# Indirect transfers of 128 rows in place of 125, in a four-layer graph network

## The chip, the cores and the metric

The kernel runs on one core of a Trainium2 chip. The metric is the device time of one execution in microseconds (us). Engines: PE is TensorE, DVE is VectorE, ACT is ScalarE, POOL is GpSimd, SP is SyncE, which here only issues plain transfers.

## The reference

`x` is 50000 x 256, with 12500 edges `src`, `dst`, an edge weight and eight attributes each. Four graph layers, each as `x = layernorm(x + layer(x))`:

```python
# L0 (GIN)        h = (1 + eps) * x + segment_sum(weight * x[dst], src);  two linear layers with batch norm and relu
# L1 (GAT)        e = exp(-leaky_relu(a1 . h[src] + a2 . h[dst]));  elu(elu(segment_sum(e * h[dst], src) / segment_sum(e, src)))
# L2 (attention)  softmax over the edges of one dst of k[src] . q[dst] + attributes;  segment_sum(v[src] * a, dst) @ Wo.T
# L3 (GAT with self loops)  softmax over edges and the node itself;  elu(segment_sum(xp[src] * w, dst) + bias)
```

## The kernel before

Edges and nodes are cut in multiples of `P = 125`: 12500 edges are `T = 100` tiles of 125, one edge to a partition, and 50000 nodes are 100 chunks of 4 x 125. A lead partition's segment can begin on another partition, so most edge stages have a 101st tile (`at.is_lead`) for the sums carried over. Stages follow each other with a barrier between them, and within one the loop `run_stages` gives each engine its steps in an order written out by hand, each step at its own lag in tiles; POOL's is `run_unrolled`. The stages, with their start in the trace:

- setup (0) and histogram, then `rank` (160): each edge's place in two sorted orders; POOL scatters the edge's record of 12 numbers (48 bytes) to each order, two scatters a tile. At the same time PE gathers second moments of `x` (`gram`).
- `segments` (599): loads the sorted records back and builds the index arrays `meta["node"]`, `meta["other"]`, `meta["write"]`. A row that is not to be written gets the index `DROP`, beyond the bounds, and is dropped.
- `gin_edges` (631): gathers `xd` and `xs` (two rows of 1 KB an edge), sums per segment, scatters `hrow`. Three indirect transfers a tile. A ring of four slots.
- `moments`, `mlp`, `nodes` (1132 to 2510): dense work on all nodes, plain transfers only.
- `gat_edges` (2510): two gathers, and scatters `x2` and `xa`; four a tile.
- `attention_scores` (3160): two gathers a tile; a segment maximum follows.
- `attention_sums` (3527): SP loads kept rows and the finished rows of the other nodes (`fin`), POOL scatters `fin` and `x3`'s second part; two a tile. SP issues six plain transfers a tile (`keep`, `load`, `load_final`, each cut in two by `CUTS`, 112 and 13 rows).
- `self_scores` (3890): one gather a tile into `V`, nothing else beside it; DVE's last steps (L2251) wait for all 100. A segment maximum follows.
- `self_sums` (4103): one scatter and one multiplication a tile on POOL.

All indirect transfers are issued by POOL through `Rows.gather` (L175) and `Rows.scatter` (L179), with one index per partition. In GIN and GAT the gather of tile t waits only until tile t - 4 has been read. Each transfer has the semaphore of its slot, which rises by 16 when the data have landed.

Of the kernel before, what the change touches and what calls it, by code (L numbers as in the profile page):

```python
# [35 lines left out]
P = 125  # L36
# [12 lines left out]
RC = 12  # L49
# [84 lines left out]
class Phase:  # L134
# [249 lines left out]
def rank(nc, env, d):  # L384
# [13 lines left out]
    place = ph.sb("place", [P, RING, 2], I32)  # L398
    recs = ph.sb("recs", [P, RING, RC])
# [18 lines left out]
    with nc.Block() as block:  # L418
# [165 lines left out]
        def _(pool):  # L584
            rows_of_edges = [Rows(ph, pool, E), Rows(ph, pool, SHIFT + E)]

            def put(at):
                s = at.slot(RING)
                pool.wait_ge(s_place, at.count(2, 2))
                for key, done in ((0, s_scat), (1, s_scat2)):  # L590
                    rows_of_edges[key].scatter(env["sorted"][key], place[:, s, key:key + 1], recs[:, s, :], done[s])
# [8 lines left out]
def segments(nc, env):  # L600
# [10 lines left out]
    with nc.Block() as block:  # L611
# [12 lines left out]
        def _(dve):  # L624
            ch = Chain(dve, s_v)
            dve.memset(nxt[:, :, :], -1.0).then_inc(s_m, 1)
            dve.memset(nxt_far[:, :], 0.0).then_inc(s_m, 1)
            dve.wait_ge(s_dma, 96)
# [3 lines left out]
            for key in range(2):  # L632
# [17 lines left out]
                ch.step(dve.tensor_copy(meta["node"][:, 0:T], k))  # L650
                ch.step(dve.tensor_copy(meta["node"][:, T:T + 1], k[:, 0:1]))
                ch.step(dve.tensor_copy(meta["other"][:, 0:T], r[:, :, 1 - key]))
# [3 lines left out]
                ch.step(dve.tensor_copy(meta["write"][:, :], tmp[:, :]))  # L656
# [18 lines left out]
def gin_edges(nc, env, d):  # L675
# [3 lines left out]
    xd, xs = ph.sb("xd", [P, RING, F]), ph.sb("xs", [P, RING, F])  # L679
    msg, hs = ph.sb("msg", [P, RING, F]), ph.sb("hs", [P, RING, F])  # L680
    acc, lead = ph.sb("acc", [P, RING, F]), ph.sb("lead", [P, F])
    am, both, hrow = ph.sb("am", [P, RING, F]), ph.sb("both", [P, RING, F + 4]), ph.sb("hrow", [P, RING, F])
# [6 lines left out]
    with nc.Block() as block:  # L689
        @block.gpsimd  # L690
        def _(pool):
            dram = Rows(ph, pool, N)

            def fetch(at):
# [33 lines left out]
        def _(dve):  # L728
# [3 lines left out]
            dve.wait_ge(s_init, 3)  # L732
# [664 lines left out]
def gat_edges(nc, env, d):  # L1397
# [6 lines left out]
    xd, xs = ph.sb("xd", [P, RING, F]), ph.sb("xs", [P, LONG, F])  # L1404
# [6 lines left out]
    elu, u, x2 = (ph.sb(n, [P, RING, F]) for n in ("elu", "u", "x2"))  # L1411
# [3 lines left out]
    xa = ph.sb("xa", [P, RING, FA])  # L1415
# [14 lines left out]
    write2, s_index = ph.sb("write2", [P, T + 1], I32), ph.sem("index")  # L1430

    with nc.Block() as block:
        @block.gpsimd
        def _(pool):
# [4 lines left out]
            def fetch(at):  # L1439
# [3 lines left out]
                if not at.is_lead:  # L1443
                    dram.gather(xd[:, s, :], env["XX"], meta["other"][:, at.col], s_d[s])
                dram.gather(xs[:, l, :], env["XX"], meta["node"][:, at.col], s_s[l])

            def put_x2(at):
                s = at.slot(RING)
                pool.wait_ge(s_x2, at.count(1, 1))
                second.scatter(env["XX"], write2[:, at.col], x2[:, s, :], s_w2[s])  # L1450

            def put_xp(at):
                s = at.slot(RING)
                pool.wait_ge(s_xa, at.count(1, 1))
                dram.scatter(env["XP"], meta["write"][:, at.col], xa[:, s, :], s_w3[s])
# [68 lines left out]
        def _(act):  # L1524
            def copy_rows(at):
# [329 lines left out]
def attention_scores(nc, env, V, score):  # L1855
# [4 lines left out]
    xd, xs, xn = ph.sb("xd", [P, RING, F]), ph.sb("xs", [P, LONG, F]), ph.sb("xn", [P, RING, F])  # L1860
# [3 lines left out]
    dst2, src2 = ph.sb("dst2", [P, T], I32), ph.sb("src2", [P, T], I32)  # L1864
# [13 lines left out]
    with nc.Block() as block:  # L1878
        @block.gpsimd
        def _(pool):  # L1880
# [3 lines left out]
            def fetch(at):  # L1884
# [4 lines left out]
                dram.gather(xd[:, s, :], env["XX"], dst2[:, at.col], s_d[s])  # L1889
                dram.gather(xs[:, l, :], env["XX"], src2[:, at.col], s_s[l])  # L1890
# [68 lines left out]
        def _(dve):  # L1959
            dve.tensor_scalar(fresh[:, :], rec[:, :, 3], -1.0, 1.0, ALU.mult, ALU.add).then_inc(s_index, 1)  # L1960
            dve.tensor_scalar(unfresh[:, :], rec[:, :, 3], 1.0, None, ALU.subtract).then_inc(s_index, 1)
            dve.scalar_tensor_tensor(out=dst2[:, :], in0=rec[:, :, 3], scalar=float(N), in1=rec[:, :, 1],
                                     op0=ALU.mult, op1=ALU.add).then_inc(s_index, 1)
            dve.tensor_scalar(src2[:, :], rec[:, :, 0], float(N), None, ALU.add).then_inc(s_index, 1)
# [562 lines left out]
```

## Time and profile before

| | us |
|---|---|
| median of 3 runs | 4388.36 |
| lowest to highest | 4388.16 to 4389.57 |
| the profiled execution | 4387.06 |
| its span on the core | 4384.2 |

The span runs from the first to the last recorded instruction; 2.9 us of the execution lie around it. All durations below come from that one execution. POOL's time for an indirect transfer is the time in which it prepares the transfer; the data move after that, on 16 DMA engines. "issue" as a releaser means that the profile shows nothing for which the engine waited.

### The profile page before, as it was taken

The page shows a single profiled execution, that of the slowest core. Times are in us where ns is not written, and L with a number is a line of the kernel's source. Part 1 is how long each engine was busy: PE and PEld are TensorE (multiplying, and loading weights), DVE is VectorE, ACT ScalarE, POOL GpSimd, SP SyncE. Part 2 cuts the span into 40 slices and gives each one's busy share as a digit, 9 for nine tenths or more (in the row PEclk, how much of TensorE's full clock was granted, in tenths as well). Part 3 has the DMA queues.
Part 4 walks back from the last instruction along what each step waited for, and adds up shares of the span by engine and source line. Part 5 has one row for each costly group of instructions (what it writes and reads, how often), then busy time and mean ns, then how long its engine had stood idle before and what let it go on. Part 6 is the DMA issues. An engine that isn't in the chain of part 4 may idle for free. (4 is left out here: it accounts for less than half of the span.)

```text
span 4384.2 us, 89512 instructions
## 1 busy us (share of the span) xinstructions
PE 3237.8 (74%) x17524; PEld 2586.2 (59%) x17524; DVE 3041.4 (69%) x10549; ACT 2653.9 (61%) x6236; POOL 2910.4 (66%) x2826
## 2 busy tenths in 40 slices
PE   4899944444899999788888676767599757730687
PEld 2799942222688888677777555555388744520465
DVE  7788853333555555677777598898777787730898
ACT  0588832222466666799999677788777646630466
POOL 0366648888344334599999988888777557767476
PEclk9999965555899999899999888787799989975899
DMA  2588843333354444898889633333354357753344
GB/s 56 160 236 236 240 110 79 80 80 79 124 164 159 159 163 160 240 292 289 292 287 293 196 89 100 98 100 99 97 127 124 89 158 213 215 140 82 102 132 114
DMA packets 437554, 685.46 MB, mean 156 GB/s; under 512 B 171062, under 2 KB 284588, under 8 KB 437396
## 3 DMA queue, kind: packets, MB, share of 16 engines
q1 hardware_dynamic: 263572, 521.77, 38.8%
q0 software_dynamic: 173824, 162.17, 15.4%
q14 instruction: 130, 1.06, 0.1%
q8 instruction: 28, 0.46, 0.0%
HBM read 352.28 MB, written 339.16 MB: 158 GB/s over the span
## 5 line engine op out<-in xcount | busy, mean ns | idle before, releaser
L1099 POOL TENSOR_TENSOR mlp_r_parts<-mlp_r,mlp_r_parts 128x500 fp32r<-128x500 f32 x200 | 253.1, 1266 | 403.9 <-ACT mlp_r_parts L1085 394.8
L1239 PE MATMUL nodes_xp<-w_self,nodes_x3T 128*125 128x256 f32 x1600 | 416.7, 390 | 67.2 <-DVE nodes_elu L1340 66.3
L793 PE MATMUL gram<-gin_both,gin_am 125*128 125x257 f32 x404 | 206.4, 666 | 266.3 <-DVE gin_both L776 266.2
L1239 PEld LDWEIGHTS nodes_xp<-w_self,nodes_x3T 128*125 128x125 f32 x1600 | 269.2, 188 | 133.0 <-ACT nodes_x3T L1280 58.0
L793 PEld LDWEIGHTS gram<-gin_both,gin_am 125*128 125x128 f32 x404 | 118.5, 323 | 354.1 <-issue 335.4
L179 POOL DMA_INDIRECT by_src<-rank_recs,rank_place x100 | 119.7, 1197 | 294.6 <-DVE rank_recs L514 294.0
L1124 DVE BATCH_NORM_STATS2 mlp_stats<-mlp_y 128x500 f32 (+1 forms) x200 | 136.3, 681 | 254.9 <-ACT mlp_y L1075 254.9
L1038 PE MATMUL mlp_y<-mlp_hT,mlp_w 128*128 128x500 f32 x1200 | 296.7, 396 | 1.8 <-DVE mlp_hT L1118 1.0
L1038 PE MATMUL mlp_y<-mlp_r_parts,mlp_w 128*128 128x500 f32 x1200 | 287.3, 388 | 0.8 <-ACT mlp_y L1075 0.8
L574 PE MATMUL gram<-rank_xc 125*128 125x257 f32 (+1 forms) x1600 | 279.1, 328 | 0.0
L1383 POOL TENSOR_TENSOR nodes_v<-nodes_elu,nodes_x 125x512 f32<-125x512 f32 x200 | 254.1, 1270 | 23.8 <-ACT nodes_x L1273 22.6
L1083 ACT ACTIVATE mlp_r<-mlp_y,affine 128x500 f32<-128x500 f32 x200 | 153.6, 768 | 181.2 <-PE mlp_y L1038 181.2
L574 PEld LDWEIGHTS gram<-rank_xc 125*128 125x128 f32 x1600 | 249.5, 191 | 22.2
L1038 PEld LDWEIGHTS mlp_y<-mlp_r_parts,mlp_w 128*128 128x128 f32 x1200 | 225.4, 188 | 47.0 <-POOL mlp_r_parts L1099 1.1
L746 DVE SCALAR_TENSOR_TENSOR gin_acc<-gin_acc,same,gin_msg 125x256 f32<-125x256 f32 x100 | 48.4, 484 | 286.3 <-ACT gin_msg L718 206.2
L1375 POOL TENSOR_SCALAR nodes_x<-nodes_u,nodes_r,nodes_nm 125x256 f32<-125x256 f32 x400 | 218.3, 556 | 41.3 <-DVE nodes_nm L1333 31.7
L1038 PEld LDWEIGHTS mlp_y<-mlp_hT,mlp_w 128*128 128x128 f32 x1200 | 218.3, 188 | 41.0 <-DVE mlp_hT L1118 1.2
L718 ACT ACTIVATE gin_msg<-gin_xd,srec 125x256 f32<-125x256 f32 x100 | 50.8, 508 | 315.7 <-DMA gin_xd<-x,other 315.7
L1340 DVE SCALAR_TENSOR_TENSOR nodes_elu<-nodes_exp,nodes_xp 125x512 f32<-125x512 f32 x200 | 136.9, 685 | 133.2 <-ACT nodes_exp L1286 133.2
L1273 ACT ACTIVATE nodes_x<-nodes_u,nodes_nm,nodes_r 125x256 f32<-125x256 f32 x400 | 219.1, 599 | 0.2 <-DVE nodes_nm L1333 0.2
L1390 POOL TENSOR_SCALAR nodes_out<-nodes_v,nodes_r,nodes_nm 125x256 f32<-125x256 f32 x400 | 218.3, 557 | 1.1 <-issue 1.1
L1926 PE MATMUL att_kq<-att_w_parts,att_xT 128*125 128x256 f32 x1200 | 167.4, 289 | 31.0 <-issue 25.1
(427 smaller groups left out, 11494.4 us busy)
## 6 DMA issues: line engine op xcount, KB each, us to landing
XX<-mlp_y SPq DMA_DIRECT2D x100, 500.0 KB
nodes_y<-XX SPq DMA_DIRECT2D x100, 500.0 KB
rank_xin<-x SPq DMA_DIRECT2D x100, 448.0 KB
XP<-rank_xc SPq DMA_DIRECT2D x100, 448.0 KB
mlp_h<-XP SPq DMA_DIRECT2D x100, 448.0 KB
nodes_x<-x SPq DMA_DIRECT2D x100, 448.0 KB
XX<-nodes_x SPq DMA_DIRECT2D x100, 448.0 KB
out<-nodes_out SPq DMA_DIRECT2D x100, 448.0 KB
```

Source lines behind the costliest of these rows:

```text
L574: mm = pe.matmul(gram[:, m, 128 * m:F + 1], xc[:, s, j, 128 * m:128 * m + 128], xc[:, s, j, 128 * m:F + 1], start=False, stop=True, skip_g ...
L793: mm = pe.matmul(gram[:, m, 0:F + 1], am[:, s, 128 * m:128 * m + 128], both[:, s, 0:F + 1], start=False, stop=True, skip_group_check=True)
L1038: mm = pe.matmul(out[:, m, 0:CH], w[:, a, k, 128 * m:128 * m + 128], rows[:, s, b, k, :], start=((k, a, b) == terms[0]), stop=((k, a, b) = ...
L1083: act.activation(r[:, s, m, :], y1[:, m, 0:CH], ACT.Relu, bias=aff[:, 1, m:m + 1], scale=aff[:, 0, m:m + 1]).then_inc(s_r, 1)
L1099: pool.tensor_tensor(rp[:, s, 1, m, :], r[:, s, m, :], rp[:, s, 0, m, :], ALU.subtract).then_inc(s_rp, 1)
L1239: pe.matmul(xp[:, b, j, :], x3T[:, s, k, P * j:P * j + P], w_self[:, k, 0:F], start=(k == 0), stop=False)
L1273: act.activation(x3[:, at.slot(LONG), j, :], u[:, at.slot(LONG), j, :], ACT.Identity, bias=nm[:, s, 1, j:j + 1], scale=r[:, s, 1, j:j + 1] ...
L1340: dve.scalar_tensor_tensor(out=el[:, s, :, :].rearrange("p j f -> p (j f)"), in0=ex[:, s, :, :].rearrange("p j f -> p (j f)"), scalar=1.0, ...
L1375: pool.tensor_scalar(x1[:, s, j, :], u[:, at.slot(LONG), j, :], r[:, s, 0, j:j + 1], nm[:, s, 0, j:j + 1], ALU.mult, ALU.add).then_inc(s_x ...
L1383: pool.tensor_tensor(v[:, at.slot(LONG), :, :], el[:, s, :, :], x3[:, at.slot(LONG), :, :], ALU.add).then_inc(s_v, 1)
L1390: pool.tensor_scalar(out[:, s, j, :], v[:, l, j, :], r2[:, l, j:j + 1], nm2[:, l, j:j + 1], ALU.mult, ALU.add).then_inc(s_out, 1)
L1926: mm = pe.matmul(out, xT[:, s, i, x0 + k, :], wp[:, j, k, w0:w0 + F], start=((k, i, j) == terms[0]), stop=((k, i, j) == terms[-1]), skip_g ...
```

## The change

Each tile that an indirect transfer reads or writes, and each index array, is allocated with 128 partitions in place of 125. `rows_of(tile)` is the view of the first 125, which the compute instructions go on using; the gathers and scatters take all 128. The three further rows have the index 0 in a gather (row 0 of the table is read and not used) and `DROP` in a scatter (nothing is written). So that they hold defined values, memsets on DVE and waits for them (`s_blank`) are added at the start of the stages. The plain transfers stay as they are, with 125 rows.

```diff
+def rows_of(tile):
+    return tile[0:P]
...
 # rank
-    place = ph.sb("place", [P, RING, 2], I32)
-    recs = ph.sb("recs", [P, RING, RC])
+    place_all, recs_all = ph.sb("place", [128, RING, 2], I32), ph.sb("recs", [128, RING, RC])
+    place, recs = rows_of(place_all), rows_of(recs_all)
...
+            dve.memset(place_all[:, :, :], DROP).then_inc(s_blank, 1)
+            dve.memset(recs_all[:, :, :], 0.0).then_inc(s_blank, 1)
+            dve.wait_ge(s_blank, 2)
...
 # segments, ahead of dve.wait_ge(s_dma, 96)
+            for meta in env["meta"]:
+                ch.go(dve.memset(meta["node"][:, :], 0.0))
+                ch.go(dve.memset(meta["other"][:, :], 0.0))
+                ch.go(dve.memset(meta["write"][:, :], DROP))
+            ch.done()
...
 # gin_edges
-                    dram.gather(xd[:, s, :], d["x"], meta["other"][:, at.col], s_d[s])
-                dram.gather(xs[:, s, :], d["x"], meta["node"][:, at.col], s_s[s])
+                    dram.gather(xd_all[:, s, :], d["x"], meta["other"][:, at.col], s_d[s])
+                dram.gather(xs_all[:, s, :], d["x"], meta["node"][:, at.col], s_s[s])
...
-                dram.scatter(env["H"], meta["write"][:, at.col], hrow[:, s, :], s_sc[s])
+                dram.scatter(env["H"], meta["write"][:, at.col], hrow_all[:, s, :], s_sc[s])
...
+            dve.memset(hrow_all[96:128, :, :], 0.0).then_inc(s_init, 1)
...
 # gat_edges (ACT waits for s_blank too)
+            dve.memset(x2_all[96:128, :, :], 0.0).then_inc(s_blank, 1)
+            dve.memset(xa_all[96:128, :, :], 0.0).then_inc(s_blank, 1)
+            dve.wait_ge(s_blank, 2)
...
 # attention_scores
+            dve.memset(dst2[:, :], 0.0).then_inc(s_blank, 1)
+            dve.memset(src2[:, :], 0.0).then_inc(s_blank, 1)
+            dve.wait_ge(s_blank, 2)
-            dve.scalar_tensor_tensor(out=dst2[:, :], in0=rec[:, :, 3], scalar=float(N), in1=rec[:, :, 1],
+            dve.scalar_tensor_tensor(out=dst2[0:P, :], in0=rec[:, :, 3], scalar=float(N), in1=rec[:, :, 1],
...
 # attention_sums: SP and ACT wait for both
+            sp.wait_ge(s_blank, 2)
...
+            dve.memset(fin_all[96:128, :, :], 0.0).then_inc(s_blank, 1)
+            dve.memset(x3_all[96:128, :, F:F + FA], 0.0).then_inc(s_blank, 1)
...
 # self_sums: ACT waits for it
+            dve.memset(out_all[96:128, :, :], 0.0).then_inc(s_blank, 1)
```

## Rows read from the trace of the kernel before

**Rows 1.** The page, part 1: busy time, share of the span and instructions of each engine.

```profile
PE 3237.8 (74%) x17524; PEld 2586.2 (59%) x17524; DVE 3041.4 (69%) x10549; ACT 2653.9 (61%) x6236; POOL 2910.4 (66%) x2826
```

**Rows 2.** Windows by stage: length, busy of PE, PEld, DVE, ACT, POOL; PEclk, DMA, GB/s.

```profile
160.00:631.00 471.00, 429.18 (x3316) 400.02 (x3313) 376.26 (x1700) 340.85 (x389) 267.38 (x200) 0.96 0.80 217
631.00:1110.00 479.00, 207.51 (x406) 118.95 (x406) 184.82 (x508) 102.06 (x201) 379.75 (x302) 0.50 0.31 78
...
2510.00:3160.00 650.00, 435.98 (x1909) 337.06 (x1909) 574.32 (x2621) 508.35 (x1513) 512.76 (x404) 0.80 0.38 97
3160.00:3480.00 320.00, 277.82 (x2160) 257.53 (x2161) 235.64 (x797) 239.52 (x693) 242.42 (x200) 0.97 0.48 121
...
3890.00:4060.00 170.00, 1.10 (x3) 0.78 (x3) 6.92 (x18) 0.00 (x0) 122.02 (x100) 0.50 0.33 79
...
4103.00:4384.00 281.00, 236.56 (x962) 166.55 (x961) 259.86 (x969) 191.42 (x591) 194.89 (x194) 0.99 0.46 126
```

**Rows 3.** Timeline of POOL in the self-loop gathers: start us, us, what [idle before].

```profile
3919.77 1.21 POOL L175 DMA_INDIRECT self_v<-XP,other  x1 [0.30 <-issue]
3921.28 1.21 POOL L175 DMA_INDIRECT self_v<-XP,other  x1 [0.30 <-issue]
```

**Rows 4.** Gathers (L175) and scatters (L179) by tile: duration ns min/median/max.

```profile
L175 POOL DMA_INDIRECT gin_xd<-x,other x100: 1211/1220/1466, 631.7 to 1092.4; - x100
...
L175 POOL DMA_INDIRECT self_v<-XP,other x100: 1207/1211/1802, 3897.6 to 4055.8; - x100
...
  issue: 207.8, 643
...
L179 POOL DMA_INDIRECT XP<-att_x_xp,write x101: 1187/1189/1484, 3556.8 to 3885.5; - x101
...
L179 POOL DMA_INDIRECT by_src<-rank_recs,rank_place x100: 1187/1187/1897, 160.1 to 593.5; - x100
```

**Rows 5.** Windows of the steady parts of GAT and attention scores, columns as above.

```profile
2560.00:3110.00 550.00, 380.01 (x1666) 296.39 (x1667) 499.11 (x2290) 442.76 (x1322) 443.74 (x349) 0.81 0.39 99
3170.00:3460.00 290.00, 257.61 (x2004) 238.64 (x2003) 215.77 (x737) 222.31 (x644) 228.10 (x189) 0.98 0.50 125
```

**Rows 6.** POOL's waits, steady rank, attention sums, self sums: us, times, longest.

```profile
POOL by_src L179 <- DVE rank_recs L514: 137.6, 97, 2.8
...
POOL XP L179 <- ACT att_x_xp L2140: 46.1, 57, 1.9
...
POOL out L179 <- ACT self_out L982: 73.0, 88, 2.0
```

**Rows 7.** Timeline of SP in the attention sums, one cycle and the next store.

```profile
3703.48 0.86 SPq L2047 DMA_DIRECT2D D<-att_x_xp  x2
3704.60 1.21 SPq L165 DMA_DIRECT2D att_xd<-D  x2
3706.07 0.83 SPq L165 DMA_DIRECT2D att_fin<-G  x2
3707.14 0.86 SPq L2047 DMA_DIRECT2D D<-att_x_xp  x2
```

**Rows 8.** DMA view of 3905 to 4050 us, the self-loop gathers alone.

```profile
DMA packets 11620, 12.09 MB, mean 83 GB/s; under 512 B 8446, under 2 KB 8896, under 8 KB 11619
...
q0 software_dynamic: 11619, 12.08, 34.8%
```

**Rows 9.** Timeline of all engines, end of the self-loop gathers.

```profile
4055.79 1.21 POOL L175 DMA_INDIRECT self_v<-XP,other  x1 [0.30 <-issue]
4060.27 0.58 DVE L2251 TENSOR_TENSOR self_top<-self_both,self_v 125x400 f32<-125x400 f32 x1 [155.81 <-DMA self_v<-XP,other]
```

**Rows 10.** SP's stores at L1467: duration ns min/median/max.

```profile
L1467 SPq DMA_DIRECT2D G<-gat_out x202: 316/317/625, 2570.1 to 3157.4; - x101
```

**Rows 11.** Timeline: DVE ahead of the segments, and first in the attention sums.

```profile
615.93 1.41 DVE L629 TENSOR_TENSOR srec<-srec,seg_far 125x1200 f32<-125x1200 f32 x1 [16.43 <-DMA seg_next_far<-by_dst]
...
3525.30 0.28 DVE L2146 MEMSET att_acc<- 125x264 f32 x1 [1.02 <-PEq L158]
```

More of the change, by code:

```diff
@@ L649, in _ @@
                 ch.step(dve.tensor_copy(meta["emit"][:, :], emit[:, :]))
-                ch.step(dve.tensor_copy(meta["node"][:, 0:T], k))
-                ch.step(dve.tensor_copy(meta["node"][:, T:T + 1], k[:, 0:1]))
-                ch.step(dve.tensor_copy(meta["other"][:, 0:T], r[:, :, 1 - key]))
+                ch.step(dve.tensor_copy(meta["node"][0:P, 0:T], k))
+                ch.step(dve.tensor_copy(meta["node"][0:P, T:T + 1], k[:, 0:1]))
+                ch.step(dve.tensor_copy(meta["other"][0:P, 0:T], r[:, :, 1 - key]))
                 ch.step(dve.tensor_scalar(tmp[:, :], emit[:, :], -float(DROP), float(DROP), ALU.mult, ALU.add))
@@ L1410, in gat_edges @@
     hn, g, e1, e2 = (ph.sb(n, [P, RING, F]) for n in ("hn", "g", "e1", "e2"))
-    elu, u, x2 = (ph.sb(n, [P, RING, F]) for n in ("elu", "u", "x2"))
+    elu, u = (ph.sb(n, [P, RING, F]) for n in ("elu", "u"))
+    x2_all, xa_all = ph.sb("x2", [128, RING, F]), ph.sb("xa", [128, RING, FA])
+    x2, xa = rows_of(x2_all), rows_of(xa_all)
     x3 = ph.sb("x3", [P, LONG, F])
@@ L1429, in gat_edges @@
     stages, AHEAD = dict(unroll=LONG, behind=LONG), 3
-    write2, s_index = ph.sb("write2", [P, T + 1], I32), ph.sem("index")
+    s_blank = ph.sem("blank")
+    write2, s_index = ph.sb("write2", [128, T + 1], I32), ph.sem("index")
     with nc.Block() as block:
@@ L1443, in fetch @@
                 if not at.is_lead:
-                    dram.gather(xd[:, s, :], env["XX"], meta["other"][:, at.col], s_d[s])
-                dram.gather(xs[:, l, :], env["XX"], meta["node"][:, at.col], s_s[l])
+                    dram.gather(xd_all[:, s, :], env["XX"], meta["other"][:, at.col], s_d[s])
+                dram.gather(xs_all[:, l, :], env["XX"], meta["node"][:, at.col], s_s[l])
             def put_x2(at):
@@ L1888, in fetch @@
                 wait(pool, s_t, at.count(1, 1 - LONG))
[L1889 to L1890 removed]
+                dram.gather(xd_all[:, s, :], env["XX"], dst2[:, at.col], s_d[s])
+                dram.gather(xs_all[:, l, :], env["XX"], src2[:, at.col], s_s[l])
             run_unrolled(pool, [(0, fetch)], T)
@@ L2067, in put_final @@
                 pool.wait_ge(s_f[s], at.uses(LONG, 32, 32))
-                dram.scatter(d["out"], env["meta"][0]["write"][:, at.col], fin[:, s, :], s_wf[s])
+                dram.scatter(d["out"], env["meta"][0]["write"][:, at.col], fin_all[:, s, :], s_wf[s])
             run_unrolled(pool, [(0, put_final), (10, put)], T + 1, LONG)
@@ L2200, in attention, with self_scores @@
         attention_sums(nc, env, d, V, score, most, ends)
-def self_scores(nc, env, V, ends, edge, loop, top):
+def self_scores(nc, env, rows, V, ends, edge, loop, top):
     ph = Phase(nc, "self1")
@@ L2218, in fetch @@
             def fetch(at):
-                dram.gather(V[:, at.col, :].rearrange("p o f -> p (o f)"), env["XP"], meta["other"][:, at.col], s_rows)
+                dram.gather(rows[:, at.col, :].rearrange("p o f -> p (o f)"), env["XP"], meta["other"][:, at.col], s_rows)
             run_unrolled(pool, [(0, fetch)], T)
@@ L2264, in self_sums @@
     den, rr = ph.sb("den", [P, RING, H1]), ph.sb("rr", [P, RING, H1])
-    t1, quo, ex, out = (ph.sb(n, [P, RING, F]) for n in ("t1", "quo", "ex", "out"))
+    t1, quo, ex = (ph.sb(n, [P, RING, F]) for n in ("t1", "quo", "ex"))
+    out_all, s_blank = ph.sb("out", [128, RING, F]), ph.sem("blank")
+    out = rows_of(out_all)
     ident = env["ident"][0:P, 0:P]
@@ L2309, in put @@
                 pool.wait_ge(s_out, at.count(1, 1))
-                dram.scatter(d["out"], meta["write"][:, at.col], out[:, s, :], s_w[s])
+                dram.scatter(d["out"], meta["write"][:, at.col], out_all[:, s, :], s_w[s])
             run_unrolled(pool, [(0, own), (7, put)], T + 1)
@@ L2436, in self_loops @@
     with ExitStack() as ctx:
-        V = ctx.enter_context(nc.sbuf_tensor("self_v", [P, T, FA], F32))
+        rows = ctx.enter_context(nc.sbuf_tensor("self_v", [128, T, FA], F32))
+        V = rows_of(rows)
         edge, loop, top, most = (ctx.enter_context(nc.sbuf_tensor(f"self_{n}", [P, T, H1], F32)) for n in ("edge", "loop", "top", "most"))
-        self_scores(nc, env, V, ends, edge, loop, top)
+        self_scores(nc, env, rows, V, ends, edge, loop, top)
         segment_max(nc, env, "selfm", top, most, H1)
@@ L2472, in graph_net @@
             "same": sb(f"same{k}", [P, T]), "lead": sb(f"lead{k}", [P, T + 1]), "lead_end": sb(f"lead_end{k}", [P, T]), "emit": sb(f"emit{k}", [P, T + 1]),
-            "node": sb(f"node{k}", [P, T + 1], I32), "other": sb(f"other{k}", [P, T], I32),
-            "write": sb(f"write{k}", [P, T + 1], I32), "carry": sb(f"carry{k}", [P, P]),
+            "node": sb(f"node{k}", [128, T + 1], I32), "other": sb(f"other{k}", [128, T], I32),
+            "write": sb(f"write{k}", [128, T + 1], I32), "carry": sb(f"carry{k}", [P, P]),
         } for k in range(2)]
```

40 lines of the change are left out of this document (25 added, 15 removed).

## The prediction, made before the changed kernel was run

> **What bounds the kernel now.** I read the page first. POOL is busy for 66% of the span, PE for 74%, DVE for 69% [rows 1], so no engine bounds the whole. The windows by stage come next, because the change touches eight of fifteen stages and each has its own limit [rows 2]. The reader is to compare, in each row, POOL's time and count with the stretch.
>
> POOL's own time is its indirect transfers. Two of them one after the other show the pattern: 1.21 us of work, then 0.30 us until the next, with no other engine named as what it waited for [rows 3]. The median of one is 1211 ns here and 1220 ns in GIN, two stages far apart, and 643 of the 702 gathers waited only for "issue" [rows 4]. So an indirect transfer costs POOL about 1.51 us, and the stages go by how many it issues per tile:
>
> - GIN edges (631 to 1110): 302 transfers, three a tile, x 1.51 = 456 of 479 us. DVE has 185 us, ACT 102, PE 208 at half clock. POOL bounds it, the others are far away.
> - First part of the self loops (3890 to 4060): 100 gathers, nothing else works. POOL bounds it.
> - GAT edges (2510 to 3160): 403 x 1.51 = 608 of 650 us. POOL bounds it, but DVE is close: in the steady stretch it works 499.1 of 550 us [rows 5].
> - Attention scores (3160 to 3480): 200 x 1.51 = 302 of 320 us. POOL bounds it, PE is close: 257.6 of 290 us [rows 5].
> - Rank (160 to 631): PE has 429 of 471 us and POOL waits for DVE's records 137.6 us in the steady part [rows 6]. PE bounds it.
> - Attention sums (3527 to 3890): POOL waits 46.1 us for ACT's rows, and SP issues six transfers a tile with no recorded wait, one cycle here 3.7 us [rows 6, 7]. POOL does not bound it.
> - Self sums (4103 to 4384): POOL waits 73.0 us for ACT [rows 6], DVE has 260 of 281 us [rows 2]. DVE bounds it.
>
> The MLP and node stages (1132 to 2510) have no indirect transfer.
>
> **What 125 rows do now.** The DMA view of the self-loop gathers tells how a transfer is cut [rows 8]. The stretch of 145 us holds 145 / 1.51 = 96 gathers of 125 rows. Packets from 512 B to 2 KB: 8896 - 8446 = 450, or 4.7 a gather; larger ones: 11619 - 8896 = 2723, or 28.4 a gather. That is five times (six packets of four rows and one of a single row): 5 engines x 25 rows = 125. The 8446 small ones are 88 a gather. If 16 of them announce the end, 72 are left, 6.5 for each of the eleven engines without rows, about as many as a busy engine has. I infer that all 16 lists are written equally long, 25 entries each, most of them filler. With 128 rows I expect 8 rows on each of 16 engines: two packets of rows per engine, 32 a gather, hardly any filler.
>
> The rule in the Trainium skill is the same (DMA: Bandwidth & Descriptors, section "Why a DMA increments its semaphore by 16 and not by 1": the count of engines is the largest up to 16 that divides the slowest dimension), which would be 5 for 125 and 16 for 128; the trace agrees with the 5.
>
> **Change, part 1: the data move faster.** The packets of these gathers take 34.8% of 16 engines over 145 us [rows 8], 807 engine-us, 8.4 a gather. On five engines that is 1.7 us, on sixteen 0.5. The last gather ends its issue at 4055.79 + 1.21 = 4057.00 and DVE starts on it at 4060.27 [rows 9], 3.3 us later; I take 1.0 us off. This is visible only where a stage ends on it: four ends of gather stages (GIN, GAT, attention scores, self scores), 4.0 us, and five last scatters at half of it, 2.5 us. In mid-stage the transfers are issued tiles ahead. Together -6.5 us. It could be worth nothing, or 9 x 1.2 = -11 us.
>
> **Part 2: what POOL pays to issue one.** No row shows an indirect transfer of another row count, so this is bounded. Lower end: nothing changes, 1.21 us. For it speaks that SP's direct transfers of 112 and 13 rows, half of each in one group, have minimum 316 and median 317 ns [rows 10]. Upper end: all of the 1.21 us goes with the list entries, 25 to 8 per engine, so 1.21 x 8/25 = 0.39 us and 0.82 us are saved. Two engines are not alike: SP's 0.32 us is a quarter of POOL's 1.21, so POOL does work that SP does not. I lean to the first end and take a quarter of the distance: 0.20 us saved per transfer. The 0.30 us between two stays.
>
> What that gives:
>
> - GIN: 302 x 0.20 = 60.4 us. All of it shows, nothing else is near (0.82 would give 248).
> - Self scores: 100 x 0.20 = 20.0 us (0.82: 82).
> - GAT: 403 x 0.20 = 80.6 us, but DVE's free time caps it: 50.9 of 550 us [rows 5], 60 us over the 650. Not every hole of DVE closes; I take two thirds, 40 us.
> - Attention scores: 200 x 0.20 = 40 us, PE's free time is 32.4 of 290, 36 us over the stage. Again about two thirds, 22 us.
> - Rank, attention sums, self sums: 0, by the limits above.
>
> Sum -142.4 us.
>
> **Part 3: what is added.** Memsets on DVE at the start of stages. att_acc's, 264 numbers a partition, takes 0.28 us [rows 11], about 1.05 ns a number. Rank: under 0.1 us. Segments: six of about 0.11 us, all before the wait for the sorted records, in which DVE stands idle 16.4 us [rows 11]: free; without that cover 0.7 us. GIN (1024 numbers, 1.1 us) and GAT (2080, 2.2 us) lie under the first gather, whose landing takes over 3 us; ACT's new wait in GAT stands ahead of its whole stage, whose first work needs that gather too: free, else 3.3 us. Attention scores: two memsets of 100 numbers now stand before the indices for which POOL waits: +0.3 us. Attention sums: 2048 and 2112 numbers, 2.1 + 2.2 us, ahead of DVE's score subtraction, ACT's exponentials behind it, and SP's first load; SP's wait holds back all loads and stores of the stage: +4.3 us. Self sums: 1024 numbers before the same kind of chain: +1.1 us. Together +5.7 us. The three extra rows per gather are 2.4% more bytes where DMA is a third busy: 0. Of the DMA traffic in the sums stage I expect no gain, SP's issue goes on as before.
>
> **Sum.** The profiled execution took 4387.06 us (span 4384.2 and 2.9 around it). 4387.1 - 142.4 - 6.5 + 5.7 = 4243.9. The median shown is 1.3 us above that execution, so 4245.
>
> **Rivals.**
>
> *Issue cost stays.* Then only parts 1 and 3 are left: -0.8 us, 4388. For it: SP's rows [rows 10], and minima only 20 ns apart whether rows go out or come in [rows 4]. Against it: the filler that must be written by someone. The Trainium skill leans to this side (same page, "Anatomy of one DMA": generating descriptors is small and many can be emitted before the cost shows); by that rule the time would be the 4388 of this rival. Chance 0.20.
>
> *Issue cost goes with the entries.* 248 + 82 + 60 + 36 = 426, so 4388 - 427 = 3961. Against it: nothing that POOL does would be fixed. Chance 0.08 for this and all beyond a saving of 0.47 us.
>
> *Slower: POOL pays per real row.* Filler is cheap and each row with its index costs: 3/125 of 1.21 us = +0.029 us a transfer, on the 1005 transfers of the four POOL-bound stages +29.1 us: 4388 + 29 - 1 = 4416. It decides from +0.009 us a transfer on (8.8 / 1005). For it: 48 B records and rows of 1 KB cost the same 1187 to 1189 ns [rows 4], as they would if it went by rows. Against it: 275 filler entries would then be nearly free. Chance 0.14.
>
> **Numbers.** Forecast (a saving of 0.03 to 0.47 us a transfer) 0.58. A measurement of this kernel tells about 0.2%, 8.8 us, from no change. Faster 0.58 + 0.08 = 0.66, same 0.20, slower 0.14. A saving of 0.47 gives 142 + 47 + 60 + 36 = 285, 4103; so 4100 to 4400 holds the forecast, the unchanged case and the edge of the slower one, 0.80.
>
> **What would show it.** The median of a POOL gather near 1.0 us instead of 1.21, the gap still 0.30; GIN's stage at about 419 us instead of 479 and the self gathers at 150 instead of 170; 32 row packets a gather and few small ones; under 3 us from the last gather to DVE; rank, attention sums and self sums within 5 us of before. A median still at 1.21 makes the prediction wrong by all of its size; one at 1.24 gives it the wrong sign.

## The result, and the profile after

The changed kernel takes 4257.87 us (median of 4, 4254.0 to 4262.55), the kernel before beside it 4388.97 us (median of 4, 4388.16 to 4390.31). The ratio is 0.9701, 95% interval 0.9685 to 0.9718. The forecast was 4245 us. The total is right to 0.3%, but that is partly luck: two of its terms came out far too large and one saving was not foreseen at all. The profiled execution of after took 4254.0 us, with a span of 4252.3 us.

The busy times and the DMA packets of the page of after, to set beside [rows 1]:

```profile
PE   3259.2 (77%) x17524; PEld 2583.0 (61%) x17524; DVE 3044.8 (72%) x10565; ACT 2654.2 (62%) x6236; POOL 2613.1 (61%) x2826
```

```profile
q0 software_dynamic: 69184, 162.68, 12.3%
```

POOL works 297.3 us less, with the same count of instructions. The queue of the indirect transfers holds 69184 packets, where the page of before has:

```profile
q0 software_dynamic: 173824, 162.17, 15.4%
```

The gathers and scatters of after by tile (min/median/max ns), which answer to [rows 4]:

```profile
L180 POOL DMA_INDIRECT gin_xd<-x,other x100: 942/1064/1222, 634.4 to 1028.0; - x100
L180 POOL DMA_INDIRECT gat_xd<-XX,other x100: 942/1278/1609, 2445.8 to 3028.7; - x100
L180 POOL DMA_INDIRECT self_v<-XP,other x100: 942/947/1657, 3794.4 to 3919.1; - x100
...
L184 POOL DMA_INDIRECT XP<-att_x_xp,write x101: 982/985/1260, 3478.5 to 3779.9; - x101
...
L184 POOL DMA_INDIRECT by_src<-rank_recs,rank_place x100: 969/971/1697, 159.4 to 589.9; - x100
```

The self gathers fell from 1211 to 947 ns: 0.26 us each, where the forecast took 0.20. The first gather of GAT did not fall: its median was 1234 ns before and is 1278. The gap between two did not move, as POOL's timeline of after shows against [rows 3]:

```profile
3907.85 0.95 POOL L180 DMA_INDIRECT self_v<-XP,other  x1 [0.30 <-issue]
3909.10 0.94 POOL L180 DMA_INDIRECT self_v<-XP,other  x1 [0.30 <-issue]
```

The stages by their windows (length, busy of PE, PEld, DVE, ACT, POOL, then PEclk, DMA share, GB/s), against [rows 2]. In order: rank, GIN, GAT, attention scores, attention sums, self scores, self sums.

```profile
160.00:634.00 474.00, 427.60 (x3309) 399.48 (x3306) 376.46 (x1705) 336.00 (x388) 245.51 (x200) 0.96 0.73 214
634.00:1048.00 414.00, 206.38 (x406) 118.27 (x406) 184.89 (x508) 102.05 (x201) 310.85 (x302) 0.51 0.29 91
2446.00:3086.00 640.00, 460.31 (x1909) 335.44 (x1909) 579.35 (x2628) 510.90 (x1513) 445.96 (x403) 0.77 0.32 99
3086.00:3407.00 321.00, 283.27 (x2200) 262.49 (x2200) 239.97 (x804) 242.17 (x700) 189.82 (x200) 0.97 0.41 122
3452.00:3794.00 342.00, 263.32 (x1316) 179.86 (x1316) 271.82 (x1208) 221.00 (x808) 209.08 (x202) 0.96 0.72 220
3794.00:3931.00 137.00, 0.85 (x3) 0.50 (x3) 8.75 (x22) 0.00 (x0) 95.45 (x100) 0.50 0.36 99
3972.00:4252.00 280.00, 238.24 (x966) 167.12 (x964) 255.93 (x972) 192.27 (x592) 170.90 (x194) 0.98 0.40 126
```

The lengths below are read from both traces and add up to the whole difference of the spans. A stage with indirect transfers counts from the first of them, the others from their first instruction; so the memsets at the head of the two sums stages fall into the rows above them.

| stage | before, us | after, us | difference | forecast |
|---|---|---|---|---|
| ahead of rank | 160.1 | 159.4 | -0.7 | 0 |
| rank and segments | 471.6 | 475.0 | +3.4 | 0 |
| GIN edges | 477.7 | 413.3 | -64.4 | -60.4 |
| MLP and nodes | 1403.0 | 1398.1 | -4.9 | 0 |
| GAT edges | 649.9 | 640.4 | -9.5 | -40 |
| attention scores | 325.8 | 321.0 | -4.8 | -22 |
| segment maximum, memsets | 39.5 | 45.1 | +5.6 | +4.3 |
| attention sums | 370.0 | 342.1 | -27.9 | 0 |
| self scores | 165.5 | 136.5 | -29.0 | -20 |
| segment maximum, memset | 40.0 | 41.8 | +1.8 | +1.1 |
| self sums | 281.2 | 279.6 | -1.6 | 0 |

Together -132.0 us. The forecast had -6.5 us more at the stage ends, spread over stages, and +0.3 in the attention scores. The MLP and node stages, which nothing touches, lasted 1398.1 to 1406.4 us in the profiled runs of after and of the twelve kernels below, so -4.9 there is scatter.

The DMA view of the self gathers of after, 3800 to 3915 us, against [rows 8]:

```profile
DMA packets 4409, 12.44 MB, mean 108 GB/s; under 512 B 1467, under 2 KB 1467, under 8 KB 4408
...
q0 software_dynamic: 4408, 12.43, 39.3%
```

115 us hold 115 / 1.25 = 92 gathers. Large packets: 4408 - 1467 = 2941, 32.0 a gather; small ones 1467, 15.9 a gather. That is two packets of rows and one closing packet for each of 16 engines. The filler packets are gone. (The stretch of before holds 91 gathers, not the 96 of the prediction: POOL's gap is not always 0.30 us there. With 91 its packets come to 29.9 large, 4.9 middle and 92.8 small a gather. The trace has their sizes: of the small ones 65.9 are of 16 B and 26.9 of 4 B, which fits six of 16 B and one of 4 B for each of eleven engines without rows, and 16 closing ones of 4 B. So the inferred filler is there.) The data also arrive sooner, as the end of that stage shows against [rows 9]:

```profile
3919.10 0.95 POOL L180 DMA_INDIRECT self_v<-XP,other  x1 [0.31 <-issue]
3921.94 0.58 DVE L2287 TENSOR_TENSOR self_top<-self_both,self_v 125x400 f32<-125x400 f32 x1 [120.42 <-DMA self_v<-XP,other]
```

From the end of the issue to DVE it is now 1.89 us, 1.4 less than before. Three points were open: what POOL's time goes by, where the gain of GAT and the attention scores went, and what made the attention sums faster.

### The profile page after: what moved, and what is told of

Read it like the earlier page. It is cut to its first block and busy times, and to the rows that moved or that the text cites. A ratio compares the mean times of both kernels' runs of the same rounds, so it can differ in the third digit from the quotient of the medians.

```text
span 4252.3 us, 89532 instructions
## 1 busy us (share of the span) xinstructions
PE 3259.2 (77%) x17524; PEld 2583.0 (61%) x17524; DVE 3044.8 (72%) x10565; ACT 2654.2 (62%) x6236; POOL 2613.1 (61%) x2826
## 3 DMA queue, kind: packets, MB, share of 16 engines
q0 software_dynamic: 69184, 162.68, 12.3%
## 5 line engine op out<-in xcount | busy, mean ns | idle before, releaser
L184 POOL DMA_INDIRECT by_src<-rank_recs,rank_place x100 | 98.0, 980 | 311.6 <-DVE rank_recs L523 311.3
```

## Experiments

Each kernel ran beside the kernel before on its own chip. The ratios are to that neighbour (its median lay between 4388.97 and 4395.99 us), so kernels are compared by ratio and by stage lengths.

### What POOL's time goes by: blocks of other row counts

**sweep** adds to the changed kernel, behind the last self gather:

```diff
+            for k, n in enumerate((128, 125, 112, 120, 96, 64, 32, 126, 100, 124, 127)):
+                for t in range(16):
...
+                    dram.gather(scratch[n][0:n, slot, :], env["XP"], meta["other"][0:n, t:t + 1], s_sw[slot])
```

> The changed kernel, with gathers added after the last one of the self scores: blocks of 16 gathers each of 128, 125, 112, 120, 96, 64, 32, 126, 100, 124 and 127 rows into a scratch tile that nothing reads. Theory L (POOL pays a fixed part and a part per list entry, rows divided by the engines used): from 1.21 us at 25 entries and 0.95 at 8, 0.0155 us an entry on 0.82; so 112 rows 0.93, 120 rows (15 engines) 0.95, 96 rows 0.92, 64 rows 0.88, 32 rows 0.85, 126 rows (14 engines, 9 entries) 0.96, 100 rows (10 and 10) 0.98, 124 rows (4 engines, 31) 1.30, 127 rows (1 engine, 127) 2.8 us. Theory R (POOL pays per row): 126 and 127 rows as 128, 64 and 32 rows far less. Theory S (all 16 engines or not): 128, 112, 96, 64, 32 rows 0.95, all the others 1.21.

It took 4521.14 us, the blocks included. Groups of its trace (busy us, mean ns; the last letters of a tile are the row count, a for 0 to j for 9, so bci is 128 and bch is 127):

```profile
L181 POOL DMA_INDIRECT self_sweep_bch<-XP,other x16 | 40.6, 2540 | 4.9 <-issue 4.9
L181 POOL DMA_INDIRECT self_sweep_bce<-XP,other x16 | 20.5, 1284 | 4.9 <-issue 4.9
L181 POOL DMA_INDIRECT self_sweep_bcf<-XP,other x16 | 19.3, 1204 | 4.9 <-issue 4.9
L181 POOL DMA_INDIRECT self_sweep_baa<-XP,other x16 | 16.0, 1003 | 4.9 <-issue 4.9
L181 POOL DMA_INDIRECT self_sweep_bcg<-XP,other x16 | 15.8, 990 | 4.9 <-issue 4.9
L181 POOL DMA_INDIRECT self_sweep_bca<-XP,other x16 | 15.7, 980 | 4.9 <-issue 4.9
L181 POOL DMA_INDIRECT self_sweep_bci<-XP,other x16 | 15.4, 963 | 6.6 <-issue 4.6 <-DMA self_v<-XP,other 2.1
L181 POOL DMA_INDIRECT self_sweep_bbc<-XP,other x16 | 14.8, 925 | 4.9 <-issue 4.9
L181 POOL DMA_INDIRECT self_sweep_jg<-XP,other x16 | 14.6, 913 | 4.9 <-issue 4.9
L181 POOL DMA_INDIRECT self_sweep_ge<-XP,other x16 | 14.4, 901 | 4.9 <-issue 4.9
L181 POOL DMA_INDIRECT self_sweep_dc<-XP,other x16 | 13.8, 863 | 4.9 <-issue 4.9
```

127 rows cost 2.7 times what 126 cost, and 124 rows cost more than 128. So it is not the rows. Divide the rows by the largest divisor up to 16 (the engines): 127/1 = 127 entries a list, 124/4 = 31, 125/5 = 25, 100/10 = 10, 126/14 = 9, 120/15 = 8, 128/16 = 8, 112/16 = 7, 96/16 = 6, 64/16 = 4, 32/16 = 2. In this order the times fall with every step, from 2540 to 863 ns. A straight line fitted to the block medians is 0.853 us + 0.0133 us an entry; it meets all eleven within 0.022 us. Theory L had named this form with 0.0155 us an entry. The prediction's upper end had let the whole 1.21 us scale (0.048 us an entry); 0.85 us of it is fixed.

By the rule of the Trainium skill (DMA: Bandwidth & Descriptors, section "Why a DMA increments its semaphore by 16 and not by 1") the engines are the largest number up to 16 that divides the slowest dimension. The trace agrees for gathers: packets show it for 125 and 128 rows, 29.9 + 4.9 and 32.0 with rows a gather, and the order of the eleven times, 2540 to 863 ns, follows it.

### The attention sums: whose gain was it?

**sums125** puts only the scatters of the attention sums back to 125 rows:

```diff
-                dram.scatter(env["XP"], meta["write"][:, at.col], x3_all[:, s, F:F + FA], s_w[s])
+                dram.scatter(env["XP"], meta["write"][0:P, at.col], x3[:, s, F:F + FA], s_w[s])
...
-                dram.scatter(d["out"], env["meta"][0]["write"][:, at.col], fin_all[:, s, :], s_wf[s])
+                dram.scatter(d["out"], env["meta"][0]["write"][0:P, at.col], fin[:, s, :], s_wf[s])
```

> The changed kernel, with the two scatters of the attention sums alone back at 125 rows (memsets and waits kept). The stage took 363 us before and takes 338 after. If the row count of these two scatters is what shortened it, it goes back to about 366 us and the kernel to about 4285; if it was something that came over from the stages ahead of it, it stays at 338 and 4258.

4292.86 us, ratio 0.9764 (0.9745 to 0.9784); the stage lasts 372.9 us again. So the 28 us are these scatters'.

**sums_slow** keeps 128 rows and gives POOL the time back that it saved, with a memset of its own ahead of each scatter:

```diff
+                pool.memset(filler[:, :], 0.0).then_inc(s_fill, 1)
+                pool.wait_ge(s_fill, len(filled))
                 dram.scatter(...)
```

> The changed kernel, with a memset of 128 numbers and a wait for it on POOL ahead of each scatter of the attention sums: about 0.25 us more of POOL's time for each of the 202, as much as the change took away, with the data on 16 engines as after. Theory D (the gain of this stage lies on the side of the data: scatters on five engines held up SP's loads): the stage stays near 338 us, the kernel near 4258. Theory P (POOL's shorter issue is the gain): the stage goes back to about 363 us, the kernel to about 4283.

4263.32 us, ratio 0.9698 (0.9679 to 0.9716); the stage lasts 342.3 us. POOL's time is worth nothing there; the data are. The same 260 us of the stage in three kernels. After:

```profile
3490.00:3750.00 260.00, 210.10 (x1067) 142.90 (x1066) 221.42 (x985) 179.15 (x656) 169.45 (x165) 1.00 0.76 235
```

sums125:

```profile
3490.00:3750.00 260.00, 194.03 (x965) 132.90 (x963) 202.64 (x892) 162.31 (x594) 183.42 (x150) 0.98 0.77 212
```

sums_slow (POOL's count has the memsets in it):

```profile
3490.00:3750.00 260.00, 212.92 (x1085) 145.43 (x1083) 224.35 (x998) 181.94 (x669) 208.85 (x335) 1.00 0.77 237
```

The DMA share is 0.76 or 0.77 in all three, while the work done is 165 scatters in after and 150 with 125 rows. The queues of after and of sums125 say what a tile costs the DMA engines:

```profile
q1 hardware_dynamic: 37482, 41.89, 55.0%
q0 software_dynamic: 7900, 19.00, 21.2%
```

```profile
q1 hardware_dynamic: 33707, 37.68, 48.4%
q0 software_dynamic: 18987, 17.28, 28.2%
```

In engine-us, the packets' time summed over the 16 engines, these are per tile (two scatters) 76.2% x 16 x 260 / 82.5 = 38.4 after, and 76.6% x 16 x 260 / 75 = 42.5 with 125 rows. The ratio is 1.11, that of the rates 165 / 150 = 1.10. Scatters alone fell from 7.8 to 5.3 engine-us each, and from 127 to 48 packets. From this I conclude that the stage goes as fast as its DMA traffic lets it, with the engines 76% busy; the runs show the scatters' row count to be the cause, and this way of its working is an inference. SP's timeline of after fits, against [rows 7]:

```profile
3624.81 0.86 SPq L2079 DMA_DIRECT2D D<-att_x_xp  x2
3625.85 0.81 SPq L170 DMA_DIRECT2D att_xd<-D  x2
3626.97 0.84 SPq L170 DMA_DIRECT2D att_fin<-G  x2
```

The store and the two loads are issued in 3.2 us (3624.81 to 3627.99), not 3.7. Whether it is the total of engine time or the load on the five engines that got all rows of a scatter, these runs do not tell: the trace names no single engine.

### The attention scores: another order on DVE

The waits of the changed kernel in this stage, 3100 to 3380 us (us in total, times, longest):

```profile
POOL att_xd L180 <- issue: 76.1, 91, 1.4
...
DVE att_stats L2007 <- DVE att_score L2035: 25.1, 90, 0.7
...
DVE att_score L2035 <- DVE att_dot L2034: 21.0, 79, 0.3
```

POOL now stands idle 0.8 us ahead of each `att_xd`, with no engine named, and DVE waits for itself: its product, sum and score of a tile follow each other, each waiting for the one before. **order128** splits them, fills the holes with the other steps, and lets PE go on after the product:

```diff
-                wait(pe, s_dot, at.count(1, -1))
+                wait(pe, s_prod, at.count(1, -1))
...
-            run_stages(dve, [(0, stats), (3, rest), (0, aggregate), (0, variance), (5, dots)], T, **stages)
+            run_stages(dve, [(0, stats), (3, rest), (5, products), (0, aggregate), (5, dots), (0, variance), (5, scores)], T, **stages)
```

> The changed kernel, in the attention scores alone: DVE's three dependent steps product, sum and score, which stand one behind the other with a wait for each, are put apart between its other steps, and PE waits for the product only. Theory C (DVE's chain with its waits sets 3.02 us a tile, just what POOL's two gathers took before): the period falls to about 2.75 us, where PE is full, the stage by 20 to 27 us, the kernel to about 4235. Theory E (PE or the landing of the gathers sets the pace): no change, 4258.

4214.42 us, ratio 0.9586 (0.9569 to 0.9604); the stage lasts 272.4 us, 48.6 less. That is about twice what the theory gave. Its window:

```profile
3100.00:3350.00 250.00, 245.62 (x2084) 244.84 (x2083) 208.23 (x764) 229.65 (x668) 184.80 (x196) 0.98 0.54 152
```

In the steady window of the changed kernel:

```profile
3100.00:3380.00 280.00, 255.47 (x1997) 236.91 (x1996) 214.39 (x726) 218.07 (x632) 173.41 (x184) 0.99 0.43 128
```

PE is busy for 245.6 of 250 us, its bound; before the reordering it was 91%. PE's busy time per instruction fell as well, from 0.128 to 0.118 us, which would account for the additional gain; why it fell was not tested. The edit has two parts, DVE's order and PE's earlier start, and no run separates them.

**order125** is the same order in the kernel before.

> The kernel before, with the same new order of DVE's steps in the attention scores. Theory C (both POOL's two gathers of 1.51 us and DVE's chain stood at 3.02 us a tile): POOL's time alone holds the period at 3.02, the kernel stays at 4388 within 5 us. If POOL was not a limit there before, it gains 20 to 27 us as in the changed kernel.

4389.39 us, ratio 0.9986 (0.9976 to 0.9995); the stage lasts 318.4 us instead of 325.8, a little more than theory C allows. Here POOL holds it; DVE's longest wait in 3170 to 3460 us is for its gathers:

```profile
DVE att_stats L1978 <- DMA att_xd<-XX,att_dst: 84.3, 95, 2.4
```

From one score on DVE to the next the traces have on average 3.10 us before (3170 to 3460 us), 3.08 in the changed kernel (3100 to 3380) and 3.03 in order125 (3170 to 3460). So in the steady part of the stage the chain with DVE's waits, and not POOL's 2 x 1.51 = 3.02 us, was already the slower one in the kernel before, by less than 0.1 us a tile. Relieving POOL alone gives 4.8 us, loosening the chain alone 7.4, and both together 325.8 - 272.4 = 53.4.

### GAT: one operation of DVE shortened

The steady window of after, against [rows 5]:

```profile
2500.00:3030.00 530.00, 388.85 (x1636) 284.88 (x1637) 491.59 (x2243) 436.42 (x1296) 385.89 (x346) 0.79 0.33 102
```

DVE is busy for 93% of it, 91% before. **lead128** leaves the 256 feature columns out of one of its sums, that of the lead partition, so that this sum takes 4 columns:

```diff
-                dve.scalar_tensor_tensor(out=lead[:, :], in0=acc[:, s, :], scalar=meta["lead_end"][:, at.col],
-                                         in1=lead[:, :], ...
+                dve.scalar_tensor_tensor(out=lead[:, F:F + H1], in0=acc[:, s, F:F + H1], scalar=meta["lead_end"][:, at.col],
+                                         in1=lead[:, F:F + H1], ...
```

> The changed kernel, with DVE's running sum for the lead partition in the GAT edges cut to 4 of its 260 columns, which leaves out the features of that sum: about 0.33 us less of DVE's time a tile, nothing else changed. Theory V (DVE is full in the GAT stage of the changed kernel, so that the shorter issue on POOL cannot show): the stage falls by 20 to 33 us, the kernel to about 4230. Theory W (POOL, or a loop of waits through ACT and PE, sets the pace): under 8 us.

4243.76 us, ratio 0.9655 (0.964 to 0.9671). The stage lasts 619.3 us, 21.1 less. The operation itself, in the changed kernel and then in lead128:

```profile
L1686 DVE SCALAR_TENSOR_TENSOR gat_lead<-gat_acc,lead_end,gat_lead x100: 470/476/485, 2460.0 to 3052.7; 125x260 f32<-125x260 f32 x100
```

```profile
L1686 DVE SCALAR_TENSOR_TENSOR gat_lead<-gat_acc,lead_end,gat_lead x100: 205/214/223, 2467.0 to 3038.7; 125x4 f32<-125x4 f32 x100
```

100 x 0.262 = 26.2 us of DVE work gone, 21.1 us of it in the stage. DVE is again busy for 93% of the same window (490.3 of 530 us).

**lead125** does this to the kernel before.

> The kernel before, with the same cut of DVE's running sum in the GAT edges. If POOL's four transfers of 1.51 us and more set the period of 6.05 us before, less work on DVE gives under 8 us. If DVE was the limit already, it gives 20 to 33 us as in the changed kernel.

4391.13 us, ratio 0.9993 (0.9983 to 1.0002); the stage lasts 650.6 us, as before. With 125 rows this DVE work costs nothing, with 128 most of it shows in the stage.

### The memsets

**both** takes order128 and moves the memsets of the two sums stages from DVE to POOL, one stage earlier, where POOL has nothing to do:

```diff
+            for tile in blanks:
+                pool.memset(tile, 0.0).then_inc(s_blank, 1)
+            pool.wait_ge(s_blank, len(blanks))
...
-            dve.memset(fin_all[96:128, :, :], 0.0).then_inc(s_blank, 1)
-            dve.memset(x3_all[96:128, :, F:F + FA], 0.0).then_inc(s_blank, 1)
```

> The changed kernel with the new order of DVE's steps in the attention scores, and with the memsets of fin, x3 and out done by POOL in the segment maximum ahead of each stage, where POOL stands idle, instead of by DVE at the stage's start. Expected on top of what the order gives: 4.3 us in the attention sums and 1.1 us in the self sums. With theory C about 4230, without it about 4252.

4213.34 us, ratio 0.9582 (0.9569 to 0.9596), not to be told from order128. The stretches ahead of the sums last 42.7 and 40.6 us, where order128 has 45.0 and 41.9: 3.6 us came back, and the attention sums took 1.3 us more. This version and order128 are both faster than the two kernels of the case.

**memset125** has all tiles, memsets and waits of the change, but its transfers take 125 rows:

```diff
-        self.pool.indirect_dma_start(out, None, table, bass.IndirectOffsetOnAxis(index, 0)).then_inc(sem, 16)
+        self.pool.indirect_dma_start(rows_of(out), None, table, bass.IndirectOffsetOnAxis(rows_of(index), 0)).then_inc(sem, 16)
...
-        self.pool.indirect_dma_start(table, bass.IndirectOffsetOnAxis(index, 0), rows, None,
+        self.pool.indirect_dma_start(table, bass.IndirectOffsetOnAxis(rows_of(index), 0), rows_of(rows), None,
```

> The changed kernel's tiles, memsets and waits, but every indirect transfer on the first 125 rows as before. Theory T (all that the change moved, apart from the memsets, comes with the 128 rows): POOL's median gather is 1.21 us again, the stages last as before (rank 471.6 us, GIN 478, GAT 650, attention sums 370, self scores 165.5), and only the memsets show: the stage between attention scores and attention sums 45 us instead of 39.5 and the one before the self sums 42 instead of 40, so 4388 + 7 = 4395 us, ratio 1.0016. Rival L (the tiles' new places and partitions matter too): some stage differs by over 3 us from before, or the two memset stages do not take the 7 us, and the ratio is under 1.0005 or over 1.003.

4392.86 us, ratio 0.9998 (0.9989 to 1.0008): under the 1.0016 of theory T, and by its own marks rival L holds. The self gathers average 1220 ns again, and the stretches ahead of the sums last 45.1 and 41.3 us, so the memsets cost what the table above has for them. DVE's two long ones in this kernel:

```profile
3526.63 1.76 DVE L2182 MEMSET att_fin<- 32x2048 f32 x1 [0.48 <-issue]
3528.78 1.82 DVE L2183 MEMSET att_x_xp<- 32x2112 f32 x1 [0.39 <-issue]
```

The gathers and the memsets are thus as T has them. The other stages kept within 3.1 us of before, except the self sums, with 276.1 us instead of 281.2; over the whole kernel that cancels most of the memsets. Why the self sums ran faster here stays open; in the changed kernel they took 279.6.

### The ends of the stages

In the changed kernel rank's stage is 3.4 us longer, although its last scatter comes 3.8 us earlier. The last scatter and SP's next load, before:

```profile
594.97 1.19 POOL L179 DMA_INDIRECT by_dst<-rank_recs,rank_place  x1 [0.30 <-DMA by_dst<-rank_recs,rank_place]
...
599.52 0.29 SPq L617 DMA_DIRECT2D srec<-by_src  x1
```

and after:

```profile
591.15 0.97 POOL L184 DMA_INDIRECT by_dst<-rank_recs,rank_place  x1 [0.30 <-issue]
602.27 0.29 SPq L626 DMA_DIRECT2D srec<-by_src  x1
```

From the scatter's end to the load it is 599.52 - 596.16 = 3.4 us before and 602.27 - 592.12 = 10.1 us after. It is not the data: the trace of after has 32 packets between 592 and 597 us, all in the first 1.0 us, and then none. The trace has an instruction of POOL there that the views do not list as work, the drain with which every stage closes. It takes 0.71 us before and 7.74 after. **rank125** puts rank's scatters alone back to 125 rows:

```diff
-                    rows_of_edges[key].scatter(env["sorted"][key], place_all[:, s, key:key + 1], recs_all[:, s, :], done[s])
+                    rows_of_edges[key].scatter(env["sorted"][key], place[:, s, key:key + 1], recs[:, s, :], done[s])
```

> The changed kernel with only rank's two scatters back at 125 rows. Theory R (the 128-row scatters of rank lengthen its end: the wait of POOL at the stage's end took 7.7 us instead of 0.7): rank's stage is 471.6 us again instead of 475, the rest as in the changed kernel, so 4254.5 us, ratio to before 0.9693. Rival W (the 3.4 us come from the memsets or the tiles' places): rank's stage stays at 475, ratio 0.9701. Rival S (125-row scatters of 1.19 us leave POOL more behind here than the end costs): rank over 476 us.

4256.88 us, ratio 0.9691 (0.9675 to 0.9707). The ratio cannot tell it from the changed kernel, but the stage can: 469.6 us, and its end:

```profile
593.38 1.19 POOL L184 DMA_INDIRECT by_dst<-rank_recs,rank_place  x1 [0.30 <-issue]
597.93 0.29 SPq L626 DMA_DIRECT2D srec<-by_src  x1
```

3.4 us from the scatter's end to the load again, with the drain at 0.71 us. So 128-row scatters lengthen it. It is so in every stage with indirect transfers; in the attention scores other work lies behind it, and the drain begins while the last gathers are still being prepared (7.05 us before, 10.32 after, ending 4.62 and 8.39 us after the last gather). The drain, in us, and the time from the end of the last transfer to the drain's end:

| stage | drain before | after | to its end, before | after |
|---|---|---|---|---|
| rank | 0.71 | 7.74 | 2.33 | 9.11 |
| GIN edges | 1.84 | 8.05 | 4.67 | 9.65 |
| GAT edges | 3.16 | 5.45 | 6.78 | 7.12 |
| attention sums | 2.82 | 8.54 | 8.90 | 11.72 |
| self scores | 1.84 | 8.21 | 5.19 | 10.19 |
| self sums | 2.42 | 8.30 | 5.13 | 9.85 |

The last two columns differ by 24.6 us in sum: that is what the change gives back at the ends. In sums125 the drain of the attention sums alone was short again (2.83 us).

In sweep, whose self scores end with 16 gathers of 127 rows, their drain took 0.38 us. Would one transfer of another kind at the end make the drain short? **tail125** and **tail127** add one to the GIN edges and the self scores, 125 or 127 rows (`rest`, `s_rest` in the self scores):

```diff
+            dram.gather(tail[0:125, :], d["x"], meta["other"][0:125, 0:1], s_tail)
```

> The changed kernel with one more gather, of 125 rows into a tile of its own that nobody reads, after the last transfer of the GIN edges and of the self scores, ahead of POOL's waits there. In the changed kernel POOL's closing instruction of these stages (a drain) takes 8.05 and 8.21 us, before the change 1.84 and 1.84. Theory E (its length hangs on the kind of the last transfer alone): it takes under 3 us in both stages. Rival A (it goes by what the stage's transfers were, over all of them): it stays within 0.5 us of 8.05 and 8.21, and both stages are 1.5 to 3 us longer than in the changed kernel. In either case the stages that are not touched keep 7.74 (rank), 5.45 (GAT), 8.54 (attention sums) and 8.30 us (self sums).

> The same with 127 rows in the additional gather, which goes to one DMA engine with a list of 127 entries: 2.54 us of POOL. Theory E: the drain is short (under 3 us) here too, since blocks of gathers that ended with 16 of 127 rows left none of over 0.5 us behind. Rival B (it was the number of transfers in those blocks, or that 16 followed each other, that made it short): it stays near 8 us. If it is short here and long with 125 rows, its length goes by how long the last lists are.

tail125 took 4270.38 us in one run, and the drains are 8.13 and 8.30 us: the last transfer does not decide. tail127 took 4276.16 us in one run; GIN's drain is 8.13 us again, and in the self scores the trace has none of over 0.5 us. The stages grew by 4.4 and 2.7 us in tail125 and by 9.6 and 3.9 us in tail127, each with its additional gather. What the drain waits for stays open; the last transfer alone does not set it, and a last gather with one long list ended it in one of two places.

## Why the prediction was right, and where it was wrong

**How a transfer is cut: right.** 32 packets of rows a gather and the filler gone, by the DMA view above.

**What POOL pays: the mechanism right, the size a little low.** The step took 0.20 us saved. It is (25 - 8) x 0.0133 = 0.23 us by the line of sweep, 0.26 by the medians of the self gathers. The gap of 0.30 us stayed. In GIN POOL's busy time fell by 379.75 - 310.85 = 68.9 us, 0.228 us a transfer, and the distance from its first to its last transfer by 69.2. GAT's fell by 512.76 - 445.96 = 66.8 us, only 0.166 us a transfer; why some of its transfers did not get shorter stays open. The self scores: from the first gather to the last 124.7 us instead of 158.2, 33.5 less. 26.3 of that is busy time and 7.2 are gaps: before has two of 3.86 and 4.02 us among those of 0.30, and the other kernels with 125 rows in that stage have two of 3.8 to 4.0 us ahead of the same two gathers; after has none. The prediction did not have these gaps, which are a quarter of the stage's gain, and their cause stays open. They are also why it counted 96 gathers where there were 91, so that a gather took 807 / 91 = 8.9 engine-us and not 8.4; its inference on the lists does not suffer from that. The rival of an unchanged issue cost and the one of a price per real row are refuted by the 947 ns, the proportional one by the 0.85 us that are fixed. The section "Anatomy of one DMA" of the Trainium skill (DMA: Bandwidth & Descriptors) calls the generation of descriptors small; for these gathers the trace differs: 25 entries a list cost 0.33 us of 1.20 by the line, 127 cost 1.69 of 2.54.

**GAT, forecast -40, measured -9.5: the cap was mis-sized.** The step took DVE's free time, 60 us, and two thirds of it. It read the right engine and too much room: DVE went only from 91% to 93%. Of its 38.4 us of idle time in 2500 to 3030 us after, 36.9 stand ahead of 17 instructions, up to 3.1 us each, and the profile names no engine for them; what they are stays open. lead125 and lead128 show the change of hands from POOL to DVE.

**Attention scores, forecast -22, measured -4.8: the wrong cap.** The step named PE's free time, 36 us. It also began from "POOL bounds it", which the 3.10 us a tile before against 3.03 in order125 do not bear out. What held was the chain of dependent operations with DVE's waits, DVE being 74% busy; with DVE's order and PE's start changed the stage gained 48.6 us, and only then was PE its bound. Busy shares did not show this limit.

**Attention sums, forecast 0, measured -27.9: the step "SP's issue goes on as before" failed.** POOL did not bound the stage, as said, and sums_slow shows it. But the step looked only for POOL's time and let the DMA side go with "I expect no gain", at a DMA share that the page had among its highest. sums125 shows that the scatters' row count makes the difference; that scatters with filler took engine time from SP's loads and stores, 42.5 engine-us a tile against 38.4, is the explanation that fits.

**The ends, forecast -6.5 us: the wrong sign.** The data do arrive 1.4 us earlier where it could be seen. But the drain became longer, 24.6 us in all with the time ahead of it. Rank's +3.4 us is this.

**Memsets, forecast +5.7, measured +7.4** in the two stretches (+5.6 and +1.8, forecast 4.3 and 1.1). The two long memsets took 3.58 us; the rest are the waits between them, 0.9 us, and work around them. Under rank, segments, GIN and GAT they were covered as said.

**The sum.** The forecasts in the table add up to -137.0 us, with -6.5 for landings beside them. Against the -137.0, GAT and the attention scores fell short by 30.5 + 17.2, rank by 3.4, the memset stretches by 2.0. The attention sums gave 27.9 more, GIN and the self scores 4.0 + 9.0 more in spite of their ends, and 7.2 us (MLP, self sums, the start) are untouched work that scattered: -137.0 + 53.1 - 40.9 - 7.2 = -132.0. The total came out near because misses of both signs offset each other, and that part is luck.

## What to carry to other kernels

Ask of an indirect transfer how many entries its longest list has: rows divided by the largest divisor up to 16. Here 128 rows in place of 125 cost three useless rows and saved 0.26 us of POOL each, and 127 rows would have doubled the price. A cap on a gain is not an engine's free time but the longest chain per tile, dependent operations on one engine included; look for it before giving a stage two thirds of its idle time. And where DMA is three quarters busy, as in the attention sums here, count the packets that a transfer no longer sends even when the engine that issues it is not the bound.

## What the runs showed of the hardware that was not expected

- Gathers of 127 rows took 2.54 us of POOL, of 126 rows 0.99, of 124 rows 1.28, of 32 rows 0.86.
- Leaving out the attention scores, a stage with 128-row transfers closed with a drain of POOL of 5.45 to 8.54 us, one with 125-row transfers with 0.71 to 3.16 us; in rank's there were no packets left on the indirect queue. One more 125-row gather at the end did not shorten it.
- The scatters of the attention sums took 5.3 engine-us each with 128 rows and 7.8 with 125; the self gathers changed less, to 39.3% x 16 x 115 / 92 = 7.9 from 8.9.
- Two limits within 0.1 us a tile of each other hid one another: relieving either gave 4.8 and 7.4 us, both 53.4.
- In the self scores two gaps of 3.8 to 4.0 us stood ahead of the same two gathers in all four kernels with 125 rows there, and none with 128.
